# Out-projection of the first stage moved behind the weighing of slot 8, and the turn of the first block's maxima ahead of slot 9

### What is the reference?

```
# 8 batches of 256 tokens x 256 features, 16 heads of 16; x and ctx in fp32
def mha(xq, xkv, Wq, bq, Wk, bk, Wv, bv, Wo, bo, mask):
    q, k, v = heads(xq @ Wq + bq), heads(xkv @ Wk + bk), heads(xkv @ Wv + bv)
    s = where(mask, q @ k.T / sqrt(16), -1e9)
    return merge(softmax(s) @ v) @ Wo + bo

x = x + mha(x, x, ...)                                # stage 0
x = x + mha(x, ctx, ...)                              # stage 1, then
x = x + relu(x @ W1 + b1) @ W2 + b2                   #   the feed-forward part
out = layernorm(x + merge(softmax(...) @ v) @ W_O.T) * gamma + beta   # stage 2, over ctx
```

### Which lines change?

Two places of the table that orders the slots are changed, with the places on VectorE and ScalarE that take their results. The out-projection of a unit of stage 0 goes from slot 7 to slot 8, where it stands behind `weigh_values`, and its residual on VectorE from slot 8 to slot 9, behind that slot's row maxima. In all stages the turn of the first block's maxima goes from the head of slot 10 to the head of slot 9, and ScalarE's copy of the turned rows (`take_max`, L863) likewise.

```
@@ AT
-    "pe_project_out": ((7, 7), (6, 6), (6, 6)), "dve_residual": (8, 7), "dve_norm": 7, "pool_rstd": 9,
+    "pe_project_out": ((8, 8), (6, 6), (6, 6)), "dve_residual": (9, 7), "dve_norm": 7, "pool_rstd": 9,
...
-    "act_max_hi": (8, 0), "dve_max_lo": (9, 1), "pe_turn_max": (10, 3), "act_take_max": (10, 3),
+    "act_max_hi": (8, 0), "dve_max_lo": (9, 1), "pe_turn_max": (9, 3), "act_take_max": (9, 3),
```

### What did one profiled run look like?

The page is one execution under the profiler, slowest core; times in us unless marked ns, Lnnn a source line. Parts: engine busy times, 40 slices in busy tenths (PEclk is TensorE's granted clock), DMA queues, the critical chain, the costliest instruction groups (busy, mean ns, idle before and its releaser), DMA issues.

```text
span 710.2 us, 16626 instructions
## 1 busy us (share of the span) xinstructions
PE 663.0 (93%) x5328; PEld 563.2 (79%) x5328; DVE 409.4 (58%) x1323; ACT 434.2 (61%) x859; POOL 261.5 (37%) x289
## 2 busy tenths in 40 slices
PE   3489999998999999999999999999999999999982
PEld 3467888887888888888889898888888878887652
DVE  3367767765776762626262626262626887788722
ACT  3337768675768774646464746464646767676550
POOL 4744546341454262222222322222223564452111
PEclk9779999999999999999999999999999999999998
DMA  3755655548565482424242424242424446635001
GB/s 109 111 101 114 175 131 116 114 122 222 129 138 117 117 180 47 114 46 112 45 112 46 135 46 136 47 135 46 135 47 136 136 107 145 153 76 108 24 24 45
DMA packets 83428, 74.53 MB, mean 105 GB/s; under 512 B 16048, under 2 KB 82480, under 8 KB 83360
## 3 DMA queue, kind: packets, MB, share of 16 engines
q1 hardware_dynamic: 79696, 67.93, 41.6%
q10 hardware_dynamic: 2544, 3.21, 1.5%
q0 software_dynamic: 1120, 2.53, 1.2%
HBM read 28.69 MB, written 6.29 MB: 49 GB/s over the span
## 4 chain that ended last, share of the span: by engine, by line
PE 82%; issue 4%; DMA 4%; DVE 3%; ACT 3%; POOL 2%; SPq 1%; ACTq 0%; DVEq 0%; POOLq 0%
PE ps_s L463 13%; PE ps_o L525 11%; PE ps_t L507 11%; PE ps_a L420 8%; PE ps_d L591 8%; PE ps_d L580 8%; PE ps_t L503 5%; PE ps_d L554 4%; PE ps_o L420 4%; PE ps_d L537 3%; PE ps_d L561 2%; DMA q_stack<-m_rows 2%; PE ps_d L564 1%; DVE ps_s L685 1%; PE ps_d L544 1%
## 5 line engine op out<-in xcount | busy, mean ns | idle before, releaser
L876 ACT ACTIVATE probs<-ps_t 128x512 f32<-128x512 f32 x384 | 227.3, 599 | 174.7 <-PE ps_t L507 172.0
L685 DVE CUSTOM_DVE_ANT_0 ps_s<-ps_s,bias 128x256 f32<-128x256 f32 x384 | 155.1, 449 | 128.4 <-PE ps_s L463 127.5
L679 DVE TENSOR_REDUCE mx<-ps_s 128x2 f32<-128x512 f32 x192 | 132.4, 690 | 110.0 <-PE ps_s L463 108.7
L507 PE MATMUL ps_t<-q_stack,k_first 100*128 100x256 f32 x384 | 115.6, 384 | 0.0
L463 PE MATMUL ps_s<-k_second,q_stack 96*128 96x256 f32 x384 | 92.8, 324 | 5.2 <-DVE mx L685 5.1
L525 PE MATMUL ps_o<-probs,v_c 128*32 128x256 f32 x1536 | 93.1, 383 | 1.1 <-ACT probs L876 0.7
L463 PE MATMUL ps_s<-k_first,q_stack 96*128 96x256 f32 x384 | 86.0, 307 | 8.1 <-ACT k_first L849 7.7
L974 POOL TENSOR_TENSOR q_parts<-qf,q_parts 128x512 fp32r<-128x512 f32 x24 | 30.5, 1272 | 143.7 <-ACT q_parts L842 143.6
L463 PEld LDWEIGHTS ps_s<-k_first,q_stack 96*128 96x128 f32 x384 | 60.4, 194 | 28.8 <-issue 22.9
L507 PEld LDWEIGHTS ps_t<-q_stack,k_first 100*128 100x128 f32 x384 | 77.3, 201 | 5.3
L503 PE MATMUL ps_t<-bias_c,ident 128*128 128x512 bf16 x192 | 76.5, 398 | 4.4 <-DMA q_stack<-m_rows 4.1
(11 more groups left out here) (112 smaller groups left out, 1035.2 us busy)
## 6 DMA issues: line engine op xcount, KB each, us to landing
q_stack<-q_parts SPq DMA_DIRECT2D x144, 128.0 KB, 3.2
k_second<-k_parts SPq DMA_DIRECT2D x144, 128.0 KB, 3.8
x_wait<-res SPq DMA_DIRECT2D x16, 256.0 KB, 2.9
xq<-x_wait SPq DMA_DIRECT2D x16, 256.0 KB, 2.9
xkv<-in_ctx SPq DMA_DIRECT2D x16, 256.0 KB, 4.1
res<-x_wait SPq DMA_DIRECT2D x16, 256.0 KB, 2.8
raw<-in_mask SPq DMA_DIRECT2D x16, 256.0 KB, 4.2
xq<-in_x SPq DMA_DIRECT2D x16, 128.0 KB, 2.7
```

The costliest lines, as they stand in the source:

```text
L507: last = mm(ps_t[slot % 2][:, k * TOKENS:(k + 1) * TOKENS], k_stack[0:MAX_ROWS, pair_of(slot), k * P:(k + 1) * P], q_stack[j][c.p][0:MAX_R ...
L679: nc.vector.tensor_reduce(mx[b.p][:, :, place[0], place[1], place[2]], ps_s[slot % 2][:].rearrange("p (t q) -> p t q", t=HALVES), AXIS.X, ...
L685: nc.vector.tensor_tensor_reduce(at, at, bias[b.p][:, q], 1.0, -HUGE, ALU.add, ALU.max, mx[b.p][:, q, place[0], place[1], place[2]:place[2 ...
L876: nc.scalar.activation(probs[:, block_of(slot), slot % BLOCK_SLOTS], ps_t[slot % 2][:], ACT.Exp, scale=SCALE).then_inc(exp_done, 1)
```

### What were the times without the change?

| | |
|---|---|
| median of 3 runs | 710.38 us (707.38 to 713.51) |
| the profiled execution | 712.01 us, its span 710.2 us, mean granted clock 0.977 |
| TensorE busy | 663.0 us, 93% of the span |
| VectorE, ScalarE, GpSimd busy | 409.4, 434.2, 261.5 us |
| TensorE's share of the chain that ended last | 82% |
| TensorE busy in 118 to 230 us (first stage's units finish) | 109.91 of 112.00 us |
| L463, scores: waits for maxima (L685) over the span | 5.1 us, 12 times |

### Faster or slower?

Slower: a run takes 1.4% more time than it did.

The changed kernel took 721.92 us (median of 6 runs, 716.03 to 723.25), the kernel before 711.57 us (6 runs, 707.38 to 717.58) in the same comparison: a ratio of 1.0136, with a 95% interval of 1.0103 to 1.0170. The change costs 7.3 to 12.1 us. The profiled execution of the changed kernel has a span of 717.7 us, 7.5 more than before, at a mean granted clock of 0.98 (0.977 before).

A forecast was written before the change was run, and what follows sets the result against it. TensorE was taken to set the time, hardly idling in the first stage's steady stretch. Losing 8 x 0.9 = 7 us in the first stage and about 0 in the other 16 units gave 717 us, range 710 to 722.

The forecast's parts named there:

- the weighing waits for K, 0.6 us of idle time, 0.75 us later at slot 9's scores: First stage, slot 8: without the out-projection as cover TensorE idles about 0.6 us; slot 9's scores begin 0.75 us later.
- K is out when it was before: First stage, ScalarE: K's taking still ends at 239.41 on the earlier trace's clock, and the weighing starts from then.
- slot 9's maxima gate slot 11's scores, so the turn taken out from between gives nothing back: First stage: slot 11's scores already waited for VectorE's maxima of slot 9, so removing the turn between them gains nothing.
- the residual behind slot 9's maxima costs 0.1 to 0.3 us more: First stage, VectorE: the residual, now behind slot 9's maxima, delays slot 10's by about 0.1 to 0.3 us.
- the other 16 units come to nothing: Units outside the first stage: only the turn moves, about 0.1 us less, nothing, or 0.14 us more; about 0 in sum.

### Why the kernel became slower, and where the forecast was off

**The main cause.** In the first stage's 8 units TensorE waits for ScalarE to take K out of the bank that the weighing of slot 8 writes. Before, the out-projection stood in slot 7 and ran through that time. Put behind the weighing, it leaves the time bare: K is out at 245.46, the weighing begins at 245.71, and TensorE has idled 0.61 us ahead of it. With only the order of the two pieces within slot 8 reversed, so that the out-projection again covers K's taking, a unit took 22.70 us instead of 23.48. That is 0.78 us of the 1.18 us that a unit had gained, and the kernel took 713.10 us instead of 721.92. (In 8 units 0.78 us make 6.2; the medians differ by 8.8, and the granted clock of the runs was higher, with a median of 0.979 as against 0.975.) With TensorE's order kept and K taken 0.58 us earlier on ScalarE, a unit shortened by 0.59 us and the kernel took 714.99 us.

**The rest of the 1.18 us** is told by the same runs. With only the turn of the maxima (TensorE's transposes of the first block's row maxima) moved ahead of slot 9, a unit took 22.44 us instead of 22.30: 0.14. With the out-projection in slot 8 ahead of the weighing, and the turn moved, it took 22.70: another 0.26. In that kernel slot 8's second score product still waits 0.28 us for the exponential of slot 6, which slot 7's out-projection had also covered; that this wait is the 0.26 is likely, but no run took it away alone. In the changed kernel it costs nothing of its own, as K comes later still. And 0.78 for K. The sum is 0.14 + 0.26 + 0.78 = 1.18 us. The pieces are not independent: the out-projection alone in slot 8 cost 0.96, so that the turn, 0.14 alone, costs 0.22 beside it.

**Forecast: the weighing waits for K, 0.6 us of idle time, 0.75 us later at slot 9's scores.** The mechanism was right. The idle time came out as forecast (0.61 us), but by luck: TensorE reached the weighing at 245.10, 0.36 us ahead of K and not 0.6, as the product that had waited for the exponential took 0.50 us and not 0.3, and the other 0.25 lie behind K's end. The term was too small: slot 9's scores came 8.02 us behind slot 5's instead of 6.85, so 1.17. Two parts of it were mis-sized. The weighing was set to start at the instant K is out, and it starts 0.25 us behind it (245.71 - 245.46; with K earlier as well, 242.65 - 242.40). And the out-projection was priced at 1.65 us, its distance to the scores behind it; with the turn behind it, it is 249.41 - 247.58 = 1.83. The 0.25 and 0.18 are the missing 0.42, up to rounding.

**Forecast: K is out when it was before.** Right: 3.93 us behind slot 5's scores in both (239.41 - 235.48 and 245.46 - 241.53). It is ScalarE's own order that fixes it. K's products start at 240.12 and take 1.58 us, so K is there at 241.70, but ScalarE works in the order of its program and takes the copy of the turned context (0.84 us) and an exponential first. The Trainium skill, in "TensorE: Matmul & The Clock Gate" under "Architectural detail", says that ScalarE's queue is strictly first in, first out; the trace agrees: moving the context behind K moved K's end by 0.58 us.

**Forecast: slot 9's maxima gate slot 11's scores, so the turn taken out from between gives nothing back.** Right against the kernel before: from slot 9's scores to slot 11's it was 1.62 us before, 1.60 after, 1.60 with the turn alone moved. Beside the moved out-projection it did give a little back: with the out-projection alone moved it was 1.70 (227.01 - 225.31 us).

**Forecast: the residual behind slot 9's maxima costs 0.1 to 0.3 us more.** This step failed. The 1.17 us at slot 9's scores are the whole lengthening of 1.18 us, so nothing is lost behind them in sum. The 0.1 us that were lost there with the out-projection alone moved are in the slower pair of scores behind it (0.43 us to the next product, where it was 0.34 before), not in the residual. This too high term partly hid the too low one of the wait: 0.9 us a unit were forecast in sum, 1.18 measured.

**Forecast: the other 16 units come to nothing.** Nearly: the second stage gained 0.11 us a unit (35.30 instead of 35.41; 35.31 with the turn alone moved), and the third lost 0.05. In the third stage the turn now idles 0.68 us in each of four units in a row for its parts of the maxima. In the timeline of the changed kernel:

```profile
576.92 1.93 PE L525 MATMUL ps_o<-probs,v_c 128*32 128x256 f32 x32
...
578.32 0.17 DVE L742 TENSOR_SCALAR rstd<-guess_bits 128x2 int32<-128x2 int32 x1
...
579.30 0.17 DVE L691 TENSOR_TENSOR mx_parts<-mx,mx_parts 128x16 fp32r<-128x16 f32 x1
579.53 0.39 PE L485 MATMUL ps_a<-ident,mx_parts 128*16 128x128 f32 x2 [0.68 <-DVE mx_parts L691]
...
581.27 0.50 PE L463 MATMUL ps_s<-k_second,q_stack 96*128 96x256 f32 x2 [0.17 <-DVE mx L685]
```

VectorE's chain of the layer norm stands ahead of the parts. The wait was not foreseen, and yet the unit is only 0.05 us longer. Over these four units the turn waits 2.7 us, while the scores' waits for VectorE's maxima fell from 1.5 to 0.8 us; that is part of why the wait adds so little, and the rest stays open.

**In sum**, 717 us were forecast, with 710 to 722 as the range, and 721.92 us were measured, at its very edge. Against the 711.57 us of before, the loss was 9.7 us (7.3 to 12.1) and not about 7, and a change within 1% had been held as likely as a loss of over 1% (0.47 and 0.46). Direction and mechanism held; the wait's term was too small by 0.42 us a unit, and the residual's, which cost nothing, hid a part of it.

### What carries over to other kernels?

A piece of work that looks free to move may be the cover of somebody else's latency: before it is moved, look not only at what it waits for, but at what the next pieces wait for and at how late those come once it is gone. Here the order of two neighbours within a slot was worth 0.78 of the 1.18 us. When a wait is priced, take the start of the waiting instruction from a row in which it did wait, not the end of what it waits for. (The kernel before had one such row, the first weighing, 0.14 us behind K: it would have shown the term, and a part of its size.) And price a piece by its distance to the kind of instruction that will really follow it.

### What was not expected of the hardware?

- From the end of ScalarE's last instruction on the bank to the start of the weighing that waited for it were 0.24 to 0.26 us in all 8 units of each kernel where it waited (245.71 - 245.46, 242.65 - 242.40). That is no fixed figure for a wait on ScalarE: at the very first weighing, which waits for K in every trace, it was 0.14 to 0.15 us (58.75 - 58.61 in the kernel before), and slot 8's second product began 0.06 us behind the exponential it waited for (244.60 - 244.54). What makes the difference is not known.

```profile
57.59 1.02 ACT L816 ACTIVATE kf<-ps_o,cols,sign 128x256 f32<-128x256 f32 x2
...
58.75 1.93 PE L525 MATMUL ps_o<-probs,v_c 128*32 128x256 f32 x32 [0.36 <-ACT kf L816]
```

- Behind the first stage's weighings of slot 8 TensorE's weight load idled for 0.41 us, whether scores (at 242.32 in the kernel before), the turn (at 241.45 with the out-projection ahead of the weighing) or, as here, the out-projection followed:

```profile
247.58 1.59 PEld L554 LDWEIGHTS ps_d<-hid,wo 128*128 128x128 f32 x8 [0.41 <-issue]
```

  The weighing works in four column tiles, the rest in the full array. The Trainium skill says, in "TensorEngine Tiling (Array Packing)" under "Key Properties", that changing the tiling mode drains TensorE; the trace agrees with that reading, though no run here took the tiles away, so that they are the reason is not shown. Putting other fp32 work behind the weighing did not avoid it.
- The out-projection took 1.65 us to the scores behind it, and 1.83 us to the turn behind it. With the scores behind it, they were slower instead (0.43 us to the next product, 248.99 - 248.56, where 0.24 is usual). The 0.19 us more are about the 0.18 by which the two distances differ, so the cost of leaving the out-projection seems to have moved to its neighbour.
